# Rotary rotations three blocks behind, seven x tiles in flight, row swaps issued from ScalarE's queue

### What is the reference?

```python
def rotate_half(x):
    x1, x2 = jnp.split(x, 2, axis=-1)
    return jnp.concatenate([-x2, x1], axis=-1)
def apply_rope(q, k, ...):
    return q * cos_q + rotate_half(q) * sin_q, k * cos_k + rotate_half(k) * sin_k
# 30 local heads: queries in blocks of 1024, keys of the block and the 512 before it, causal
# 2 global heads: all 8192 keys, causal
out = jnp.concatenate([out_local, out_global], axis=1)
attn = jnp.einsum('blp,hp->blh', out, Wo) + bo          # q, k, v = x @ Wq.T, x @ Wk.T, x @ Wv.T

def quantize(w):
    gamma = jnp.mean(jnp.abs(w))
    return jnp.clip(jnp.round(w / (gamma + 1e-8)), -1.0, 1.0)
def ffn(x, w1, w2, w3):                                  # hidden size 5632
    return (sigmoid(x @ quantize(w1).T) * (x @ quantize(w2).T)) @ quantize(w3).T

x = x + layernorm(attn_layer(layernorm(x)))
x = x + layernorm(ffn(layernorm(x)))
```

### Which lines change?

- The row swaps of every rotation are issued by ScalarE right behind its copy to `RAW`, on ScalarE's DMA queue; SyncE no longer waits for `RAW`. VectorE's rotation stands three blocks behind the projection where it stood two behind. One projection of the first stage, `("q", 0, 0)`, is computed two x tiles later.
- The first stage has seven x buffers; the three new ones lie where `STG` lies later, so the first `STG` loads follow the last normalised tile.
- In the first stage ScalarE copies finished users out one x tile later than before.
- The two last weights of the output projection have a semaphore of their own, waited for ahead of the 15th of 16 matmuls.
- In the feed-forward ScalarE's sums of |w2| (`absum(1, ...)`) and its sigmoids change their order: each sigmoid pair now stands ahead of the sums.

(Left out of the diff: declarations of semaphores, and the same index change in VectorE's normalisation.)

```diff
--- before.py
+++ after.py
@@ -69,7 +69,7 @@
 def need_of(u):
 
     n = {"v": 2 * u[-1] + 2, "k": 4 * u[-1] + 4, "q": 4 * u[-1] + 8}[u[0]]
-    return 12 if n > 8 else n
+    return 10 if u == ("q", 0, 0) else 12 if n > 8 else n
 
 
 def gap_of(xs, c):
@@ -278,7 +278,8 @@
         XG = at("XG", H0 + 81920, 4096, BF16)
         HID = at("HID", H0, 45056, BF16)
         ATT = at("ATT", A0, 16384, BF16)
-        XI = at("XI", A0, 8192, F32)
+        XIA = at("XIA", A0, 8192, F32)
+        XIB = at("XIB", T0, 6144, F32)
         WQK = at("WQK", M0, 4096, BF16)
         WV = at("WV", M0 + 8192, 4096, BF16)
         WK15 = at("WK15", M0 + 16384, 2048, BF16)
@@ -365,6 +366,8 @@
         vr = lambda g, tt: VR[:, ((g % 2) * 12 + tt) * 256:((g % 2) * 12 + tt) * 256 + 256]
         rawb = lambda j, W: RAW2[:, 0:W] if j % 3 == 2 else RAW[:, (j % 3) * 512:(j % 3) * 512 + W]
         rotb = lambda j, W: ROT2[:, 0:W] if j % 3 == 2 else ROT[:, (j % 3) * 512:(j % 3) * 512 + W]
+        xi = lambda i: (XIA[:, (i % 7) * 2048:(i % 7) * 2048 + 2048] if i % 7 < 4 else
+                        XIB[:, (i % 7 - 4) * 2048:(i % 7 - 3) * 2048])
         vg = lambda kt: VG[:, kt * 128:(kt + 1) * 128]
         ex3 = lambda s: EX[:, (s % 4) * 1024:(s % 4 + 1) * 1024].rearrange("p (h q) -> p h q", h=2)
         stg = lambda i: STG[:, (i % 4) * 1024:(i % 4 + 1) * 1024]
@@ -525,24 +529,12 @@
 
         @block.sync
         def _(y):
-            for i in range(4):
-                y.dma_start(XI[:, i * 2048:(i + 1) * 2048], d_xl.ap()[i * 128:(i + 1) * 128, :]
+            for i in range(7):
+                y.dma_start(xi(i), d_xl.ap()[i * 128:(i + 1) * 128, :]
                             ).then_inc(l_x[i], 16)
             y.dma_start(CF[:, :], d_cf.ap()).then_inc(l_t, 16)
             y.dma_start(CL[:, :], d_cl.ap()).then_inc(l_t, 16)
             y.dma_start(SL[:, :], d_sl.ap()).then_inc(l_t, 16)
-            def swap(n):
-
-                j = ROPE_N[n]
-                W = 256 if USERS[n][0] == "x" else 512
-                raw = rawb(j, W)
-                rot = rotb(j, W)
-                y.wait_ge(a_u, EV_N[n])
-                if j >= 3:
-                    y.wait_ge(v_rp, j - 2)
-                y.dma_start(rot[0:128:2, :], raw[1:128:2, :]).then_inc(l_rot[j % 3], 16)
-                y.dma_start(rot[1:128:2, :], raw[0:128:2, :]).then_inc(l_rot[j % 3], 16)
-
             def stage(i):
                 it = ITEM_LIST[i][1]
                 if i >= 4:
@@ -558,24 +550,17 @@
                     src = d_w1.ap()[it[1] // 2, :, (it[1] % 2) * 1024:(it[1] % 2 + 1) * 1024]
                 y.dma_start(stg(i), src).then_inc(l_stg[i % 4], 16)
 
-            for i in range(4, 12):
-                y.wait_ge(v_xn, i - 3)
-                y.dma_start(XI[:, (i % 4) * 2048:(i % 4 + 1) * 2048],
-                            d_xl.ap()[i * 128:(i + 1) * 128, :]).then_inc(l_x[i % 4], 16)
-                if i == 8:
-                    swap(USER[("k", 0, 0)])
+            for i in range(7, 12):
+                y.wait_ge(v_xn, i - 6)
+                y.dma_start(xi(i), d_xl.ap()[i * 128:(i + 1) * 128, :]).then_inc(l_x[i % 7], 16)
+            y.wait_ge(v_xn, 12)
             for i in LOAD_AT.get(-1, []):
                 stage(i)
-            for u in (("k", 0, 1), ("q", 0, 0), ("k", 0, 2), ("q", 0, 1)):
-                swap(USER[u])
             for b in range(L14 + 12):
-                for n in DONE_IN.get(b - 1, []):
-                    if b > 0 and n in ROPE_N:
-                        swap(n)
                 for i in LOAD_AT.get(b, []):
                     stage(i)
                 for c in range(NCH):
-                    if b == (XS[c - 1][1] + 4 if c else 0):
+                    if b == (XS[c - 1][1] + 5 if c else 0):
 
                         if c:
                             y.wait_ge(v_rp, ROPE_N[USER[("x", c - 1)]] + 1)
@@ -662,7 +647,7 @@
                 g.dma_start(wo(i), d_wo.ap()[i]).then_inc(l_wo, 16)
             g.wait_ge(t_av, G1)
             for i in (14, 15):
-                g.dma_start(wo(i), d_wo.ap()[i]).then_inc(l_wo, 16)
+                g.dma_start(wo(i), d_wo.ap()[i]).then_inc(l_woc, 16)
 
         @block.tensor
         def _(t):
@@ -731,9 +716,11 @@
                     ins = t.matmul(dst[:, :], SEL, DL[:, :], start=False, stop=True)
                 elif u[0] == "o":
                     _, tc, hs = u
-                    t.wait_ge(l_wo, 256)
+                    t.wait_ge(l_wo, 224)
                     t.wait_ge(v_at, 32 if tc >= 4 else 31)
                     for pc in range(lo, hi):
+                        if pc == 14:
+                            t.wait_ge(l_woc, 32)
                         ins = t.matmul(dst[:, :], ATT[:, pc * 1024 + tc * 128:pc * 1024 + tc * 128 + 128],
                                        wo(pc)[:, hs * 512:(hs + 1) * 512],
                                        start=(pc == 0), stop=(pc == 15))
@@ -1089,9 +1076,9 @@
                 sig(v.tensor_tensor(WT[i % 4][:, :], WT[i % 4][:, :], LQ[:, :], ALU.subtract), v_q)
 
             for i in range(12):
-                v.wait_ge(l_x[i % 4], 16 * (i // 4 + 1))
+                v.wait_ge(l_x[i % 7], 16 * (i // 7 + 1))
                 own()
-                stats4(XI[:, (i % 4) * 2048:(i % 4 + 1) * 2048], BNS(i))
+                stats4(xi(i), BNS(i))
                 own()
                 sig(v.bn_aggr(LMV(i), BNS(i)), v_ls)
                 if i:
@@ -1140,8 +1127,8 @@
                         second_norm(USERS[n][1])
                 for i, it in ITEM_AT.get(b, []):
                     item(i, it)
-                for n in DONE_IN.get(b - 2, []):
-                    if b > 1 and n in ROPE_N:
+                for n in DONE_IN.get(b - 3, []):
+                    if b > 2 and n in ROPE_N:
                         rope(n)
                 if b in (NB + 6, NB + 10):
                     j = (b - NB - 6) // 4
@@ -1255,6 +1242,11 @@
                                          AF.Copy), a_own)
                     sig(s.activation(raw, pb[:, 0:W], AF.Copy, scale=0.125 if u[0] == "q" else 1.0),
                         a_u)
+
+                    rot = rotb(j, W)
+                    own()
+                    s.dma_start(rot[0:128:2, :], raw[1:128:2, :]).then_inc(l_rot[j % 3], 16)
+                    s.dma_start(rot[1:128:2, :], raw[0:128:2, :]).then_inc(l_rot[j % 3], 16)
                 elif u[0] == "v":
                     _, g, i = u
                     if g >= 2:
@@ -1310,12 +1302,12 @@
                     evac_x(i - 1)
                 for n in pre:
                     u = USERS[n]
-                    if need_of(u) == i - 1:
+                    if need_of(u) == i - 2:
                         evac(n)
             evac_x(11)
             for n in pre:
                 u = USERS[n]
-                if need_of(u) == 12:
+                if need_of(u) >= 10:
                     evac(n)
             def denominators(b):
 
@@ -1389,12 +1381,13 @@
                 sig(s.activation(JK[:, :], fs(p), AF.Abs, accum_out=SUMC[:, j:j + 1]), a_ab)
 
             s.wait_ge(v_q, 1)
-            for j in range(NF + 3):
-                if j < NF:
-                    absum(1, j)
-                if j >= 3:
-                    sigmoid(2 * (j - 3))
-                    sigmoid(2 * (j - 3) + 1)
+            for j in range(NF):
+                sigmoid(2 * j)
+                sigmoid(2 * j + 1)
+
+                for k in ((j,) if j < 2 else (2 * j - 2, 2 * j - 1) if j < 5 else (j + 3,)):
+                    if k < NF:
+                        absum(1, k)
             for j in range(NF):
                 absum(2, j)
             for n in range(24):
```

More of the change, by code:

```diff
@@ L396, in build_nc @@
         l_t = sem("l_t")
-        l_x = [sem("l_x%d" % i) for i in range(4)]
+        l_x = [sem("l_x%d" % i) for i in range(7)]
         l_wqk = [sem("l_wqk0"), sem("l_wqk1")]
@@ L404, in build_nc @@
         l_wo = sem("l_wo")
+        l_woc = sem("l_woc")
         l_bo = sem("l_bo")
@@ L928, in norm_local @@
                 sig(v.tensor_scalar(XN[:, (i % 2) * 2048:(i % 2 + 1) * 2048],
-                                    XI[:, (i % 4) * 2048:(i % 4 + 1) * 2048],
+                                    xi(i),
                                     LMV(i)[:, 0:1], LRS[:, i % 4:i % 4 + 1],
```

### Where does the old version spend its time?

How to read it: one execution, slowest core, us unless ns; L and a number is a source line. 1 busy time by engine, 2 the same in 40 slices (tenths; PEclk the granted TensorE clock), 3 DMA queues, 4 the chain that set the end, 5 groups by cost and what they waited for, 6 DMA issues and landing times.

```text
span 2180.8 us, 35773 instructions; the slowest of 8 cores (2160.9 to 2180.8 us)
## 1 busy us (share of the span) xinstructions
PE 1960.8 (90%) x11362; PEld 943.9 (43%) x11526; DVE 1331.5 (61%) x1893; ACT 907.0 (42%) x1263; POOL 32.1 (1%) x61
## 2 busy tenths in 40 slices
PE   4789888889798999885997789999999999999997
PEld 3544444445454455431333334444444444444443
DVE  5456666767676667632357645555477776664666
ACT  2354454555454555676672244444433222000004
POOL 0000000000000000001000000000000000000000
PEclk8899899999999999997999899999999999999999
DMA  8578878888888788739012288888799887433533
GB/s 230 150 191 210 213 218 222 237 229 252 217 246 230 210 230 223 237 127 196 21 39 116 80 306 307 304 304 300 266 339 342 307 308 270 174 137 134 193 136 154
DMA packets 108147, 469.31 MB, mean 215 GB/s; under 512 B 13504, under 2 KB 30656, under 8 KB 75072
## 3 DMA queue, kind: packets, MB, share of 16 engines
q1 hardware_dynamic: 99616, 432.82, 58.9%
q0 software_dynamic: 8208, 34.08, 9.4%
q10 hardware_dynamic: 144, 0.11, 0.0%
HBM read 480.46 MB, written 8.39 MB: 224 GB/s over the span
## 4 chain that ended last, share of the span: by engine, by line
PE 75%; DMA 11%; DVE 5%; issue 4%; ACT 4%; SPq 1%; DVEq 0%; ACTq 0%; POOL 0%; POOLq 0%
PE pS L852 18%; PE pU L702 11%; PE pS L894 6%; PE pU L711 6%; DMA STG<-w_t 5%; PE pAV L852 4%; PE pDN L852 4%; PE pU L737 4%; PE pAV L804 4%; PE pS L780 3%; PE pU L894 3%; DMA STG<-x_rest 3%; PE pU L721 2%; PE pDN L811 2%; PE pDN L894 2%
## 5 line engine op out<-in xcount | busy, mean ns | idle before, releaser
L852 PE MATMUL pS<-X,WT 128*128 128x512 bf16 x1847 | 415.2, 382 | 12.4 <-ACT HID L1381 8.7
L1389 ACT ACTIVATE JK<-FS 128x2048 bf16<-128x2048 f32 x88 | 168.1, 1910 | 352.1 <-DMA FS<-w_t 351.6
L1086 DVE TENSOR_SCALAR WT<-FS,ST 128x2048 bf16<-128x2048 f32 x130 | 167.2, 1286 | 233.1 <-PE pS L852 83.0
L1351 ACT ACTIVATE EX<-pS,CF 128x1024 bf16<-128x1024 f32 (+1 forms) x320 | 300.7, 989 | 12.2 <-PE pS L780 12.1
L702 PE MATMUL pU<-XL,WQK 128*128 128x512 bf16 x1184 | 283.5, 392 | 8.4 <-issue 5.0
L852 PEld LDWEIGHTS pS<-X,WT 128*128 128x128 bf16 x1888 | 185.7, 98 | 236.4 <-issue 17.4
L711 PE MATMUL pU<-WV,XL 128*128 128x256 bf16 x1536 | 187.5, 283 | 0.8 <-DMA WV<-wv_t 0.8
L702 PEld LDWEIGHTS pU<-XL,WQK 128*128 128x128 bf16 x1232 | 119.4, 101 | 154.1 <-issue 32.4
L1089 DVE TENSOR_TENSOR WT<-WT,LQ 128x2048 bf16<-128x2048 bf16 x132 | 161.7, 1225 | 14.1 <-DVE LQ L1087 0.5
L711 PEld LDWEIGHTS pU<-WV,XL 128*128 128x128 bf16 x1536 | 154.3, 102 | 35.0 <-issue 10.9
L1087 DVE TENSOR_SCALAR LQ<-FS,ST 128x2048 bf16<-128x2048 f32 x130 | 166.3, 1279 | 0.0
(11 more groups left out here) (153 smaller groups left out, 2061.6 us busy)
## 6 DMA issues: line engine op xcount, KB each, us to landing
FS<-w_t SPq DMA_DIRECT2D x218, 1024.0 KB, 7.0
STG<-x_rest SPq DMA_DIRECT2D x104, 512.0 KB, 6.2
STG<-x_rest_t SPq DMA_DIRECT2D x104, 512.0 KB, 5.8
STG<-w_t SPq DMA_DIRECT2D x88, 512.0 KB, 7.2
XI<-x_loc SPq DMA_DIRECT2D x12, 1024.0 KB, 8.8
ROT<-RAW SPq DMA_DIRECT2D x160, 64.0 KB, 3.8
WV<-wv_t POOLq DMA_DIRECT2D x8, 1024.0 KB, 12.9
WQK<-wq_t POOLq DMA_DIRECT2D x16, 512.0 KB, 8.8
```

The source lines that it names most:

```text
L852: ins = t.matmul(FB[n % 6], wtile(i)[:, dc * 128:(dc + 1) * 128], x2(dc, th), start=(dc == 0), stop=(dc == 15))
L1086: sig(v.tensor_scalar(WT[i % 4][:, :], src, RG(m), 0.5, ALU.mult, ALU.is_gt), v_own)
L1351: sig(s.activation(ex3(st)[:, :, c0:512], pS[k][:, :].rearrange("p (h q) -> p h q", h=2)[:, :, c0:512], AF.Exp, bias=BL(kt) if a < 15 else ...
L1389: sig(s.activation(JK[:, :], fs(p), AF.Abs, accum_out=SUMC[:, j:j + 1]), a_ab)
```

### How long did it take before?

| what | value |
| --- | --- |
| median of 3 runs | 2188.27 us (2186.05 to 2372.97) |
| the profiled execution: its time, and the span of its slowest core | 2182.76 us, 2180.8 us |
| TensorE matmuls busy | 1960.8 us, 90% |
| VectorE, ScalarE busy | 1331.5 us (61%), 907.0 us (42%) |
| 0 to 110 us (12 x tiles): TensorE busy, granted clock, DMA share, GB/s | 65.75 us, 0.86, 0.71, 189 |
| 110 to 790 us (local heads): the same | 606.15 us, 0.95, 0.81, 223 |
| 790 to 1040 us (global heads): the same, and ScalarE busy | 206.30 us, 0.92, 0.75, 198; 164.82 us |
| 1040 to 1130 us: the same | 87.09 us, 0.99, 0.08, 29 |
| 1130 to 1560 us: the same | 391.40 us, 0.96, 0.65, 239 |
| 1560 to 2180 us: the same | 604.09 us, 0.99, 0.64, 229 |

### Faster or slower?

Run time went down by 1.1%.

The kernel after takes 2166.6 us (median) against 2192.11 us for the kernel before in the same comparison: ratio 0.989, 95% interval 0.9851 to 0.9929. That is faster by about 1.1%, or some 24 us. The profiled execution took 2167.53 us, its slowest core 2165.7 us.

What follows compares the result with a forecast made beforehand. The prediction took TensorE to set the time through nearly the whole run, losing time in single long waits where the change acts. Terms: -10 - 25 - 9 - 7 + 15 = -36 us, giving 2152 us, range 2124 to 2184 us.

Steps and rivals of the forecast that it cites:

- First stage: First stage, TensorE's 33.2 us wait for normalised tiles: seven tiles in flight should save about 10 us of 17.3 us.
- VectorE held up by row swaps: Attention stage: VectorE's late accumulator copy costs TensorE 32.0 us; a separate queue and more slack should save 25 us.
- that second cause: Attention stage: VectorE also stands still for loads queued by SyncE behind an unready swap; no size of its own.
- The extra block of slack: Attention stage: one more block of slack, with a separate queue, should remove most of VectorE's lateness; together 25 us.
- Weights of the output projection: Wait on the output weights: splitting it should save about 9 of 11.0 us.
- Order of the sigmoids: Feed-forward: the changed sigmoid order should save about 7 of 8.7 us of TensorE's waits.
- ScalarE's issues: ScalarE's queue, between copy and exponentials: two issues per rotation, 106 times, 112 us in all; charged about 15 us.
- The strongest rival: Every ScalarE issue delays the exponentials in full: +112 us against 51 us saved, 2249 us; chance of slower 0.05.

### Why the forecast of 2152 us came near, and where its steps missed

The main cause of the measured outcome: moving the row swaps to ScalarE freed SyncE's queue and gained 25.9 us in the stage of the local heads (with all swaps back on SyncE that stage took 771.5 us, in the kernel after 745.6 us), and the same move gave 22.1 us back in the stage of the global heads, where the two issues stand ahead of the exponentials (146.5 us, with swaps on SyncE 124.4 us). Net, the move gained nothing that can be told from the noise: with all swaps on SyncE the kernel took 0.9897 of the time before, with all on ScalarE 0.989. So most of the kernel's gain of 24 us comes from the order of the sigmoids (9.2 us) and the first stage (6.5 us). The forecast was a gain of 36 us; the direction and the range were right, the sum was too high by some 12 us.

- **First stage, forecast -10 us, measured -6.5 us.** Right in direction, too large, and not where it was forecast. TensorE's waits for `XN`, the normalised tiles, did not shrink (33.2 us, then 33.3 us on the slowest cores); those for `XL`, ScalarE's copies, did (10.0 us, then 2.4 us). With four buffers instead of seven, all else as after, the stage took 3.8 us longer (and the waits for `XN` were 38.5 us), so the seven tiles gave about that much. The x loads landed later one by one (a median of 21.1 us for the first four buffers; before 8.8 us, and 9.4 us with four buffers again), as more of them were in flight at once.
- **VectorE held up by row swaps, 53.0 us in 9 waits, forecast -25 us, measured -20.1 us in the local stage.** The size was near by luck, since this step of the reasoning was wrong. The 53.0 us were read for the whole span; by stage only 0.3 us of them lie in the local heads, 33.7 us in the global ones, and the rest in the first stage. After the change they are 55.6 us. What held VectorE up were `STG` loads (113.7 us, then 58.4 us) that SyncE issued late, since it stood waiting for `RAW`. The forecast named that second cause too, but without a number. TensorE's gain was also wider than the copy `AVC` of the value accumulator that the forecast counted (32.0 us in that stage, then 4.4 us): its waits there for masked exponentials fell from 15.5 to 0.7 us and other waits for exponentials ahead of the value products from 9.0 us to none, while 18.8 us of waits behind ScalarE's copy to `RAW` came in, as ScalarE now waits for a free `RAW` buffer. The extra block of slack, counted as a part of the gain, isn't one: with the swaps back on SyncE and three blocks of slack the local stage took 771.5 us against 765.7 us in the kernel before, and with the swaps on ScalarE and two blocks it took 740.7 us against 745.6 us with three.
- **Weights of the output projection, forecast -9 of 11.0 us.** Missed. TensorE waits 9.7 us for `WOB`, the two weights issued ahead of those that got a semaphore of their own; all sixteen are issued within about 40 us of one another in one queue and `WOB` takes a median of 46.6 us to land. The stretch up to the last global values gained 2.9 us. A wait named by its last releaser doesn't tell how far behind it the next one ends.
- **Order of the sigmoids, forecast -7 us, measured -9.2 us.** Right. With the old order alone put back, the stretch of the w1 and w2 products took 592.9 us instead of 583.7 us. TensorE's one wait of 8.7 us is gone, and the clock at the start of that stretch is higher: between 1257 and 1300 us the granted clock was 0.88 in the kernel before and 1.00 after.
- **ScalarE's issues, forecast +15 us, measured +22.1 us in the global stage.** The sign and the place on the path (between the copy and the exponentials) were right, the term too small, and it was spread over 106 rotations where most of it falls on the nine of the global stage. In the local stage a whole projection of about 3.5 us stands between two scores and seems to cover the issue for the most part (waits for `EX` rose there from 10.4 to 19.6 us); in the global stage only half a projection of 1.9 us does. The missing factor was the clock: nine waits of 2.1 to 2.8 us took the place of nine of 0.6 to 1.1 us, and at eight of them the granted clock fell to its lower level, so that TensorE was busy 12.9 us longer for the same matmuls. The forecast had no term for that.
- **The strongest rival, every issue delaying the path in full (+112 us, 2249 us),** did not come true. Placed behind the exponentials the same issues ran beside them and cost nothing that shows (123.5 us for the stage).

The Trainium skill, page "DMA: Bandwidth & Descriptors", section "Issuing engines are not separate DMA queues", says that DMAs started by different engines run on the same 16 DMA engines and interleave, and that starting them from several engines saves only the sequencer's time to start them, usually small beside the DMA itself. The trace is in line with both: on a queue of their own the swaps landed no sooner (a median of 5.1 us, before 3.7 us), and the two issues of a swap took 0.47 and 0.62 us. But what those issues stand behind or ahead of was worth far more: SyncE no longer waited 374.3 us for `RAW` ahead of its loads, worth 25.9 us in one stage, and ScalarE's issues ahead of the exponentials cost 22.1 us in another, while the bytes moved were the same (469.31 MB in both).

### What carries over to other kernels?

Read waits by stage before a term is made of them: a sum over the span can lie in another stage than the one that it is charged to. A DMA that must wait for a producer should not stand in the queue that feeds another engine; moved to the producer's own queue, its issue belongs behind the work that is on the critical path, where it runs beside that work (moved there in the stage of the global heads, it made this change worth 1.9% instead of 1.1%; in the stage of the local heads it wasn't tried). And where an engine's waits grow, price the granted clock of the stretch as well as the waits.

### What was not expected of the hardware?

- Nine waits of 2.1 to 2.8 us for the exponentials stand in the global stage of the kernel after, each behind a rotation's copy, and the granted clock of that stretch is 0.80 against 0.88 before and 0.92 with the issues moved behind the exponentials. None of them is long: at 936 us TensorE idled 2.26 us, worked 0.39 us and idled 0.70 us, and from 938.87 us its matmuls ran at the lower level of 1.2 GHz. The clock fell in the last 1.7 us of five of these waits and within 2.4 us of the end of three others. At the ninth, 912 us, TensorE did the same as at 936 us, and the clock stayed at 1.00 until 925 us. The wait makes the fall likely, then, and doesn't settle it; the clock also fell three times in the same stage of the kernel before, where no wait for ScalarE's exponentials is over 1.1 us and no other wait over 3.9 us.
- The second issue of a swap took up to 2.13 us on ScalarE's queue (0.62 us in the median), and up to 2.30 us on SyncE's.
- A swap's two issues cost ScalarE nothing that shows while activations run (0.47 and 0.60 us beside exponentials that follow one another without a gap), and 1.47 us of idle time where they follow a wait for the copy just before them.
